# Two-instruction subtractions on GpSimd and new instruction orders in an attention and mixture-of-experts block

## The chip, the cores and the metric

One Trainium2 chip, all 8 cores. Every core runs the same program on its own 512 of the 4096 tokens, with all the weights, and the cores don't talk to each other. The metric is the device time in microseconds (us) of the slowest core.

## What is computed

One transformer block in float32. Attention here mixes the 16 heads of one token (16 x 16 scores for each token), not tokens with each other. The second half is a gated network: a shared expert of 352 rows, and 16 experts of 176 rows, of which a router picks 4 for each token.

```python
x = x + attn(layernorm(x))          # x: 4 x 1024 tokens, 256 wide
x = x + ffn(layernorm(x))
# attn: qkv = x @ W_qkv; scores[t] = q[t] @ k[t].T / 4 (16 x 16 heads), softmax, @ v[t]; @ W_out + b_out
# ffn:  scores = sigmoid(x @ gate_w.T); best 2 of 4 groups of experts, best 4 experts in them, weights normalised
h1 = einsum('td,eid->tei', xt, W1); h3 = einsum('td,eid->tei', xt, W3)
g  = silu(h1) * h3 * combine[:, :, None]
y  = einsum('tei,edi->td', g, W2)
z  = (silu(xt @ Ws1.T) * (xt @ Ws3.T)) @ Ws2.T
return y + z
```

## The kernel before

A core's 512 tokens are four tiles of 128 (`t` is 0 to 3). Each float32 matrix is split into a high part (a copy in the type fp32r) and a low part (the value minus its high part), and each product is three: high x high, high x low, low x high.

**Weights.** All weights of a core lie side by side in 18 thousand columns and come in by 25 DMAs on SP's queue. They are split in 43 pieces of mostly 512 columns, in order: pieces 0 and 1 are W_q and W_k, 2 is W_v, 3 is W_out, 4 the router (32 columns), 5 to 10 the first group of expert rows, 11 to 16 the second and so on to 42. ScalarE copies the high part (`split_piece` of `scalar`, L227), GpSimd subtracts the low part (L411), and VectorE does so for the pieces named in `LO_ON_VECTOR` (L97, L465). `wait_split` (L195) lets TensorE wait until enough pieces are done.

**Attention of a tile** runs through all engines: `statistics`, `moments`, `variance` on VectorE, `inverse_deviation` on GpSimd (L417), `normalised` on VectorE, `n1_transposed` on TensorE, `n1_hi` and `n1_lo` (high part on ScalarE, low part on VectorE), `queries_keys` and `values` on TensorE, `queries_keys_out` and `values_out` on ScalarE, `qk_transposed` and `v_transposed` on VectorE (L530, L538), `dots` and `v_grouped` on TensorE, `maximum`, `shift`, `score_transposed` on VectorE (L543, L548, L554), `softmax_exp` on ScalarE, `attended` on TensorE, `divided` on VectorE (L561 to L567), `att_transposed`, `att_hi`, `att_lo`, `projection`, `residual`.

**Router and experts.** A second norm (`n2_transposed`, `n2_hi`, `n2_lo`) feeds `router`, `router_exp` on ScalarE and `routing`, 15 short dependent steps on VectorE (L587 to L623). The expert rows are cut in 7 groups for each tile: five of 512 rows, one of 384, one of 224. With `k` counting 28 (tile, group) pairs: `up(k, 0)` and `up(k, 1)` on TensorE make h1 and h3, `silu(k)` on ScalarE, `gated(k)` on VectorE, `g_transposed(k)` on TensorE, `g_split(k)` on ScalarE, `g_rest(k)` on VectorE, `down(k)` on TensorE. `up(k + 1, 0)` needs `silu(k)` done, because there is one h1 bank; `silu(k + 1)` needs `g_transposed(k)` done, because there is one buffer g.

**The order** of all this is written out by hand, one list for each engine (L296 to L402 ScalarE, L437 to L456 GpSimd, L656 to L797 VectorE, L947 to L1098 TensorE). Each engine runs its list in order; a step that waits holds up everything behind it on its engine. Exp and Silu need different tables of ScalarE: going from one to the other costs an `ACT_TABLE_LOAD`.

Of the kernel before, what the change touches and what calls it, by code (L numbers as in the profile page):

```python
# [19 lines left out]
F32 = mybir.dt.float32  # L20
F32R = mybir.dt.float32r
ALU = mybir.AluOpType
# [74 lines left out]
LO_ON_VECTOR = {1, 3, 11, 13, 22, 35}  # L97


def build(nc, x, weights, b_out, out):  # L100
    with ExitStack() as ctx:
# [119 lines left out]
        def _(act):  # L221
# [76 lines left out]
            split_piece(2, 3, 4, 5)  # L298
            queries_keys_out(0)
            split_piece(6)  # L300
            values_out(0)
            split_piece(7, 8, 9, 10, 11)
            values_grouped(0)
            split_piece(12, 13, 14, 15)
            softmax_exp(0)
            split_piece(16)
            n1_hi(1)
            split_piece(17, 18, 19, 20)
            n1_hi(2)
            split_piece(21)  # L310
            queries_keys_out(1)
            split_piece(22)
            n1_hi(3)
            split_piece(23)
            values_out(1)
            split_piece(24)
            att_hi(0)
            split_piece(25, 26, 27, 28, 29, 30)
            values_grouped(1)
            split_piece(31, 32, 33)  # L320
            softmax_exp(1)
            split_piece(34)
            n2_hi(0)
            split_piece(35)
            queries_keys_out(2)
            split_piece(36)
            values_out(2)
            split_piece(37)
            silu(0)
            router_exp(0)  # L330
            split_piece(38, 39)
            att_hi(1)
            split_piece(40, 41, 42)
            values_grouped(2)
            g_split(0)
            silu(1)
            g_split(1)
            silu(2)
            softmax_exp(2)
            queries_keys_out(3)  # L340
            g_split(2)
            silu(3)
            n2_hi(1)
            g_split(3)
            silu(4)
            router_exp(1)
            g_split(4)
            silu(5)
            silu(6)
            g_split(5)  # L350
            att_hi(2)
            silu(7)
            g_split(6)
            values_out(3)
# [4 lines left out]
            softmax_exp(3)  # L359
            n2_hi(2)  # L360
            g_split(9)
            silu(10)
            router_exp(2)
            g_split(10)
            silu(11)
            values_grouped(3)
            g_split(11)
            silu(12)
            silu(13)
            g_split(12)  # L370
            att_hi(3)
            silu(14)
            g_split(13)
            g_split(14)
            silu(15)
            g_split(15)
            silu(16)
            n2_hi(3)
            g_split(16)
            silu(17)  # L380
            router_exp(3)
# [3 lines left out]
            silu(19)  # L385
            silu(20)
            g_split(19)
            silu(21)
# [16 lines left out]
        def _(pool):  # L405
            tt = nc.gpsimd.tensor_tensor

            def split_piece(*pieces):
                for k in pieces:
                    pool.wait_ge(piece_hi, k + 1)  # L410
                    tt(w_lo[:, piece_cols(k)], unsplit(k), w_hi[:, piece_cols(k)].bitcast(F32),  # L411
                       ALU.subtract).then_inc(piece_lo_p, 1)
# [25 lines left out]
            split_piece(0, 2)  # L438
            add_bias(0)
            split_piece(4, 5, 6, 7, 8)  # L440
            inverse_deviation(0, 1)
            split_piece(9, 10)
            inverse_deviation(0, 2)
            add_bias(1)
            split_piece(12)
            inverse_deviation(0, 3)
            add_bias(2)
            split_piece(14)
            add_bias(3)
            split_piece(15, 16, 17, 18, 19, 20, 21)  # L450
            inverse_deviation(1, 0)
            split_piece(23, 24, 25, 26, 27, 28, 29, 30, 31, 32, 33, 34)
            inverse_deviation(1, 1)
            split_piece(36, 37, 38, 39, 40, 41, 42)
# [4 lines left out]
        def _(dve):  # L459
# [200 lines left out]
            split_piece(1)  # L660
            n1_lo(0)
            split_piece(3)
            qk_transposed(0)
            statistics(0, 1)
            v_transposed(0)
            moments(0, 1)
            statistics(0, 2)
            maximum(0)
            variance(0, 1)
            shift(0)  # L670
            moments(0, 2)
            score_transposed(0)
            normalised(0, 1)
            variance(0, 2)
# [3 lines left out]
            split_piece(11)  # L678
            n1_lo(1)
            normalised(0, 2)  # L680
            split_piece(13)
            normalised(0, 3)
            n1_lo(2)
            divided(0)
            n1_lo(3)
            qk_transposed(1)
            att_lo(0)
            v_transposed(1)
            maximum(1)
            residual(0)  # L690
            shift(1)
            statistics(1, 0)
            score_transposed(1)
            moments(1, 0)
            variance(1, 0)
            split_piece(22)
            normalised(1, 0)
            n2_lo(0)
            divided(1)
            qk_transposed(2)  # L700
            v_transposed(2)
            routing(0, *range(15))
            att_lo(1)
            gated(0)
            maximum(2)
            residual(1)
            g_rest(0)
            gated(1)
            statistics(1, 1)
            shift(2)  # L710
            moments(1, 1)
            score_transposed(2)
            variance(1, 1)
            g_rest(1)
            split_piece(35)
            gated(2)
            normalised(1, 1)
            qk_transposed(3)
            g_rest(2)
            gated(3)  # L720
            n2_lo(1)
            g_rest(3)
            gated(4)
            routing(1, *range(15))
            g_rest(4)
            gated(5)
            divided(2)
            gated(6)
            g_rest(5)
            att_lo(2)  # L730
            gated(7)
            g_rest(6)
# [4 lines left out]
            v_transposed(3)  # L737
            finish(0)
            g_rest(7)
            gated(8)  # L740
            normalised(1, 2)
            maximum(3)
            shift(3)
            score_transposed(3)
            g_rest(8)
            gated(9)
            n2_lo(2)
            g_rest(9)
            gated(10)
            routing(2, *range(15))  # L750
            g_rest(10)
            gated(11)
            g_rest(11)
            gated(12)
            divided(3)
            gated(13)
            g_rest(12)
            att_lo(3)
            gated(14)
            g_rest(13)  # L760
            residual(3)
            statistics(1, 3)
            finish(1)
            moments(1, 3)
            variance(1, 3)
            g_rest(14)
            normalised(1, 3)
            gated(15)
            g_rest(15)
            gated(16)  # L770
            n2_lo(3)
            g_rest(16)
            gated(17)
# [364 lines left out]
```

## Time and profile before

| | |
|---|---|
| time, median of 3 runs | 199.29 us (199.19 to 200.67) |
| the profiled execution's own time | 199.24 us |
| its span, first to last instruction, slowest core | 197.5 us (cores 195.3 to 197.5) |
| TensorE busy with products | 163.8 us, 83% |
| VectorE busy | 114.1 us, 58% |
| ScalarE busy | 84.3 us, 43% |
| GpSimd busy | 56.7 us, 29% |
| DMA | 12.22 MB, nearly all of it in the first 44 us |

The profile is of the slowest core of one execution. PE is TensorE (PEld its weight loads), DVE is VectorE, ACT is ScalarE, POOL is GpSimd, SP is the engine that issues the loads. PEclk is the clock that TensorE was granted, as a share of 2.4 GHz: 0.50 is 1.2 GHz. The chain follows the last instruction back to what released it, and so on to the start. `xN` is a count of instructions.

### The profile page before, as it was taken

Reading aid. Unit: us, or ns where it says so; the run is one execution under the profiler, and the core shown is the slowest. Engines: PE = TensorE matmul, PEld = TensorE weight load, DVE = VectorE, ACT = ScalarE, POOL = GpSimd, SP = SyncE. Lnnn points to the kernel's source line nnn. Section 1 sums busy time; section 2 is a strip of 40 time slices with the busy share of each in tenths; the row PEclk is TensorE's granted clock in tenths of the full one; section 3 lists DMA queues with packets and bytes.
Section 4 is the critical chain, followed back from the end, with each engine's and each line's share of the span. In section 5 each row is a group of like instructions: output and inputs, shape, how many; then the busy total and the mean of one; then the engine's idle time right before and its main releaser. Section 6 shows DMA issues by size and latency. Waiting matters only on the chain.

```text
span 197.5 us, 3316 instructions; the slowest of 8 cores (195.3 to 197.5 us)
## 1 busy us (share of the span) xinstructions
PE 163.8 (83%) x1264; PEld 140.9 (71%) x1264; DVE 114.1 (58%) x305; ACT 84.3 (43%) x149; POOL 56.7 (29%) x61
## 2 busy tenths in 40 slices
PE   0264294889929997999999899999997998999982
PEld 0153183768718786999878789988886996888881
DVE  6416986786996894565498274627456423333441
ACT  0628767776934265542225754212255111222210
POOL 6359699929990097000000000001000000000000
PEclk9996558557975999999999999999999999999999
DMA  5999999940000000000000000000000000000000
GB/s 104 188 344 307 278 295 332 328 160 3 0 3 0 0 0 0 3 0 3 2 27 3 0 0 0 3 0 27 3 0 2 2 3 0 27 0 0 3 0 27
DMA packets 4784, 12.22 MB, mean 62 GB/s; under 512 B 640, under 2 KB 1920, under 8 KB 4768
## 3 DMA queue, kind: packets, MB, share of 16 engines
q1 hardware_dynamic: 4720, 11.88, 19.7%
q0 software_dynamic: 48, 0.13, 0.9%
q8 instruction: 10, 0.16, 0.3%
q14 instruction: 6, 0.05, 0.1%
HBM read 11.49 MB, written 0.52 MB: 61 GB/s over the span
## 4 chain that ended last, share of the span: by engine, by line
PE 70%; DVE 9%; ACT 8%; DMA 5%; issue 4%; SPq 2%; ACTq 0%; DVEq 0%
PE h L807 31%; PE y L941 19%; PE gps L924 6%; DMA loaded<-weights 5%; PE scores L807 5%; ACT L285 3%; PE scores L855 3%; PE pa L807 3%; PE ops L876 2%; ACT g L285 2%; SPq L206 2%; DVE work L530 1%; DVE work L548 1%; PE pa L818 1%; ACT w_hi L227 1%
## 5 line engine op out<-in xcount | busy, mean ns | idle before, releaser
L807 PE MATMUL h<-w_hi,xt 128*128 128x512 f32 (+2 forms) x224 | 67.8, 388 | 4.2 <-ACT g L285 4.1
L411 POOL TENSOR_TENSOR w_lo<-loaded,w_hi 128x512 fp32r<-128x512 f32 (+3 forms) x37 | 46.1, 1273 | 6.0 <-ACT w_hi L227 6.0
L807 PEld LDWEIGHTS h<-w_hi,xt 128*128 128x128 f32 x224 | 37.8, 191 | 11.6 <-ACT g L285 5.4
L292 ACT ACTIVATE g_hi<-gps 128x512 fp32r<-128x512 f32 (+2 forms) x28 | 15.4, 551 | 64.9 <-PE gps L924 64.9
L645 DVE TENSOR_TENSOR g_lo<-gps,g_hi 128x512 fp32r<-128x512 f32 (+2 forms) x28 | 17.7, 632 | 32.1 <-ACT g_hi L292 32.1
L807 PE MATMUL h<-w_lo,xt 128*128 128x512 f32 (+2 forms) x112 | 32.6, 372 | 0.0
L637 DVE SCALAR_TENSOR_TENSOR g<-g,comb,h 128x176 f32<-128x176 f32 (+6 forms) x88 | 25.1, 342 | 12.8 <-ACT g L285 9.2
L941 PE MATMUL y<-w_hi,g_hi 128*128 128x256 f32 (+1 forms) x100 | 28.7, 287 | 1.5 <-DVE g_lo L645 1.4
L941 PE MATMUL y<-w_lo,g_hi 128*128 128x256 f32 (+1 forms) x100 | 28.1, 281 | 0.0
L941 PE MATMUL y<-w_hi,g_lo 128*128 128x256 f32 (+1 forms) x100 | 28.1, 281 | 0.0
L227 ACT ACTIVATE w_hi<-loaded 128x512 fp32r<-128x512 f32 (+3 forms) x43 | 24.2, 606 | 6.1 <-DMA loaded<-weights 5.9
L417 POOL TENSOR_TENSOR rstd<-var,neg_half 128x1 f32<-128x1 f32 x8 | 4.8, 604 | 72.4 <-DVE var L500 72.4
L285 ACT ACTIVATE g<-h 128x512 f32<-128x512 f32 (+2 forms) x28 | 15.3, 546 | 20.7 <-PE gps L924 20.6
L807 PEld LDWEIGHTS h<-w_lo,xt 128*128 128x128 f32 x112 | 20.6, 191 | 3.5
L941 PEld LDWEIGHTS y<-w_hi,g_hi 128*128 128x128 f32 (+1 forms) x100 | 18.8, 188 | 3.4 <-DVE g_lo L645 2.5
L941 PEld LDWEIGHTS y<-w_lo,g_hi 128*128 128x128 f32 (+1 forms) x100 | 18.8, 188 | 0.7
L941 PEld LDWEIGHTS y<-w_hi,g_lo 128*128 128x128 f32 (+1 forms) x100 | 18.9, 189 | 0.0
L924 PE MATMUL gps<-ident,g 128*128 128x128 f32 (+1 forms) x100 | 15.9, 278 | 0.0
L807 PE MATMUL scores<-w_hi,nt 128*128 128x512 f32 (+1 forms) x32 | 11.5, 467 | 3.7 <-DVE nt L512 2.8
L924 PEld LDWEIGHTS gps<-ident,g 128*128 128x128 f32 (+1 forms) x100 | 12.1, 142 | 0.5
L807 PEld LDWEIGHTS scores<-w_hi,nt 128*128 128x128 f32 x32 | 7.8, 267 | 5.8 <-DVE w_lo L465 3.2
L855 PE MATMUL scores<-work 32*64 32x64 f32 x256 | 7.3, 269 | 5.3 <-DVE work L530 4.9
(93 smaller groups left out, 184.4 us busy)
## 6 DMA issues: line engine op xcount, KB each, us to landing
loaded<-weights SPq DMA_DIRECT2D x18, 512.0 KB, 17.3
loaded<-weights SPq DMA_DIRECT2D x4, 256.0 KB, 6.1
out<-xs SPq DMA_DIRECT2D x4, 128.0 KB, 1.7
xs<-x SPq DMA_DIRECT2D x1, 384.0 KB, 9.1
loaded<-weights SPq DMA_DIRECT2D x1, 192.0 KB, 15.7
xs<-x SPq DMA_DIRECT2D x1, 128.0 KB, 2.9
bias<-b_out POOLq DMA_DIRECT2D x1, 128.0 KB, 6.8
loaded<-weights SPq DMA_DIRECT2D x1, 128.0 KB, 19.9
```

Of the source, the lines that this page charges most:

```text
L206: sp.dma_start(loaded[k][:], weights[:, LOAD_AT[k]:LOAD_AT[k + 1]]).then_inc(load_in[k], 16)
L227: copy(w_hi[:, piece_cols(k)], unsplit(k), ACT.Copy).then_inc(piece_hi, 1)
L285: copy(g[:, :n], h1[:, :n], ACT.Silu).then_inc(silu_done, 1)
L292: copy(g_hi[:r, :n], gps[:r, :n], ACT.Copy).then_inc(ghi_done, 1)
L411: tt(w_lo[:, piece_cols(k)], unsplit(k), w_hi[:, piece_cols(k)].bitcast(F32), ALU.subtract).then_inc(piece_lo_p, 1)
L417: tt(rstd[:, i:i + 1], var[:, i:i + 1], neg_half[:], ALU.pow).then_inc(n_rstd[norm], 1)
L637: last = vec.scalar_tensor_tensor(g[:, c0:c1], g[:, c0:c1], comb[t][:, e:e + 1], h3[:, c0:c1], ALU.mult, ALU.mult)
L645: vec.tensor_tensor(g_lo[:r, :n], gps[:r, :n], g_hi[:r, :n].bitcast(F32), ALU.subtract).then_inc(glo_done, 1)
L807: last = mm(to, left(lp, k), right(rp, k), start=(n == 0 and k == 0), stop=(n == 2 and k == KD - 1))
L855: last = mm(scores[64 * u:64 * u + 64, at:at + ROWS64], qkvt[quarter, 0, four, :], qkvt[quarter, 1, four, :], start=True, stop=True)
L924: last = nc.tensor.transpose(gps[:r, j * P:(j + 1) * P], g[:, j * r:(j + 1) * r], ident[:])
L941: last = mm(y[:, :D], gp[:r, rows], wp[:r, w], start=(grp == 0 and j == 0 and m == 0), stop=(grp == GROUPS - 1 and j == c - 1 and m == 2), ...
```

## The change

GpSimd's subtraction of a piece becomes two instructions, one for each half of its columns (256 of 512), of which only the second raises the semaphore. `LO_ON_VECTOR` changes, still 6 of 43 pieces. All four lists are put in another order. Nothing else changes: the same steps run, with the same sizes, and SP's list of loads is the same.

```diff
-LO_ON_VECTOR = {1, 3, 11, 13, 22, 35}
+LO_ON_VECTOR = {10, 34, 35, 36, 37, 40}
...
 # GpSimd, split_piece
-                    tt(w_lo[:, piece_cols(k)], unsplit(k), w_hi[:, piece_cols(k)].bitcast(F32),
-                       ALU.subtract).then_inc(piece_lo_p, 1)
+                    cols, half = piece_cols(k), (PIECE_AT[k + 1] - PIECE_AT[k]) // 2
+                    tt(w_lo[:, cols][:, :half], unsplit(k)[:, :half], w_hi[:, cols][:, :half].bitcast(F32), ALU.subtract)
+                    tt(w_lo[:, cols][:, half:], unsplit(k)[:, half:], w_hi[:, cols][:, half:].bitcast(F32),
+                       ALU.subtract).then_inc(piece_lo_p, 1)
```

The lists around the steps that the prediction speaks of, one step to a line joined by commas (`a > b` is the order before, then after):

```text
ScalarE before: split 0 1, n1_hi(0), split 2 3 4 5, queries_keys_out(0), split 6, values_out(0), split 7..11, values_grouped(0), ...
ScalarE after:  split 0 1, n1_hi(0), split 2, queries_keys_out(0), split 3, values_out(0), split 4..9, values_grouped(0), ...
ScalarE before: ... n2_hi(0), split 35, queries_keys_out(2), split 36, values_out(2), split 37, silu(0), router_exp(0), split 38 39,
                att_hi(1), split 40 41 42, values_grouped(2), g_split(0), silu(1), ...
ScalarE after:  ... queries_keys_out(2), softmax_exp(1), values_out(2), n2_hi(0), split 32..35, router_exp(0), split 36, silu(0),
                att_hi(1), split 37..40, values_grouped(2), g_split(0), silu(1), ...
Exp among Silu before: silu 0 | router 0 | silu 1 2 | softmax 2 | silu 3 4 | router 1 | silu 5..9 | softmax 3 | silu 10 | router 2 |
                silu 11..17 | router 3 | silu 18..27
Exp among Silu after:  router 0 | silu 0 1 2 | softmax 2 | silu 3..6 | router 1 | silu 7..13 | router 2 | silu 14 15 | softmax 3 |
                silu 16..20 | router 3 | silu 21..27
GpSimd after:   inverse_deviation(0,0), split 0 1, add_bias(0), split 2 3 4, inverse_deviation(0,1), split 5..8, inverse_deviation(0,2),
                add_bias(1), inverse_deviation(0,3), split 9, add_bias(2), add_bias(3), split 11..18, inverse_deviation(1,0),
                split 19..33 38 39 41 42, inverse_deviation(1,1), ...
VectorE after:  ... n1_lo(2), qk_transposed(1), divided(0), n1_lo(3), v_transposed(1), maximum(1), att_lo(0), shift(1), residual(0),
                statistics(1,0), moments, variance, score_transposed(1), normalised(1,0), qk_transposed(2), n2_lo(0), v_transposed(2),
                divided(1), routing(0), gated(0), att_lo(1), maximum(2), g_rest(0), gated(1), shift(2), score_transposed(2), g_rest(1),
                gated(2), split 34 35 36 37, g_rest(2), gated(3), split 40, g_rest(3), gated(4), residual(1), ...
TensorE before: ... up(0,0), router(0), up(0,1), up(1,0), att_transposed(1), dots(2), v_grouped(2), projection(1), g_transposed(0), up(1,1),
                up(2,0), down(0), g_transposed(1), up(2,1), queries_keys(3), up(3,0), down(1), g_transposed(2), up(3,1), ...
TensorE after:  ... router(0), up(0,0), up(0,1), att_transposed(1), up(1,0), dots(2), v_grouped(2), g_transposed(0), up(1,1),
                up(2,0), down(0), g_transposed(1), up(2,1), up(3,0), down(1), g_transposed(2), up(3,1), down(2), up(4,0),
                g_transposed(3), up(4,1), projection(1), down(3), up(5,0), ...; up(7,1), g_transposed(6), attended(2), queries_keys(3), up(8,0), ...
TensorE, end:   before up(26,1), up(27,0), down(25), g_transposed(26), up(27,1); after up(26,1), down(25), g_transposed(26), up(27,0), up(27,1)
```

## Rows read from the trace of the kernel before

**Rows 1.** Windows by stage: each engine's busy time (instructions), PEclk, DMA share, GB/s.
```profile
45.00:64.77 19.77, 15.02 (x151) 11.93 (x149) 14.88 (x36) 12.00 (x21) 14.15 (x12) 0.78 0.01 2
64.77:88.98 24.21, 23.12 (x170) 20.67 (x171) 17.35 (x55) 11.60 (x16) 8.99 (x8) 1.00 0.00 1
88.98:197.50 108.52, 101.61 (x728) 89.14 (x726) 51.98 (x164) 33.91 (x61) 1.10 (x2) 1.00 0.02 6
```
**Rows 2.** The chain, first part: start us, us, what.
```profile
5.02 9.32 DMA loaded<-weights
...
14.90 0.59 ACT work L241
...
16.41 1.05 DVE work L530
...
41.50 4.18 PE scores L807 x12
```
**Rows 3.** Timeline of TensorE: the first products of `queries_keys(0)`.
```profile
9.29 1.19 PE L807 MATMUL scores<-w_hi,nt 128*128 128x512 f32 x2 [2.82 <-DVE nt L512]
```
**Rows 4.** The chain from the first Silu to `up(2, 0)`.
```profile
48.99 1.28 ACT L285
...
61.22 0.87 PE gps L924 x4
...
62.73 1.28 ACT L285
...
64.77 1.62 PE h L807 x6
```
**Rows 5.** Windows of VectorE alone: `n1_lo(2)` to `gated(0)`, `routing(0)`, `routing(1)`.
```profile
30.62:60.24 29.62, 24.29 (x50) 0.72 0.38 127
52.41:59.18 6.77, 6.19 (x22) 0.85 0.01 2
83.09:86.24 3.15, 2.57 (x22) 1.00 0.00 0
```
**Rows 6.** Timeline of VectorE: one instruction without GpSimd at work, one beside it.
```profile
42.99 0.68 DVE L465 TENSOR_TENSOR w_lo<-loaded,w_hi 128x512 fp32r<-128x512 f32 x1
...
69.51 1.47 DVE L465 TENSOR_TENSOR w_lo<-loaded,w_hi 128x512 fp32r<-128x512 f32 x1
```
**Rows 7.** Timeline of GpSimd: instructions of 256 and of 512 columns.
```profile
25.12 0.73 POOL L424 TENSOR_TENSOR xs<-xs,bias 128x256 f32<-128x256 f32 x1
25.80 1.72 POOL L411 TENSOR_TENSOR w_lo<-loaded,w_hi 128x512 fp32r<-128x512 f32 x1
...
28.06 0.81 POOL L424 TENSOR_TENSOR xs<-xs,bias 128x256 f32<-128x256 f32 x1
...
69.15 1.28 POOL L411 TENSOR_TENSOR w_lo<-loaded,w_hi 128x512 fp32r<-128x512 f32 x1
70.39 1.74 POOL L411 TENSOR_TENSOR w_lo<-loaded,w_hi 128x512 fp32r<-128x512 f32 x1
```
**Rows 8.** The chain from `up(2, 0)` on, one row for each kind of step.
```profile
69.64 1.39 PE scores L807 x6
71.03 1.39 PE h L807 x6
72.42 1.42 PE y L941 x12
73.83 0.45 PE gps L924 x4
...
81.82 0.57 PE pa L807 x6
...
86.45 1.08 PE ops L876 x32
```
**Rows 9.** Waits of TensorE from 64 us on: total us, times, longest.
```profile
PE h L807 <- ACT g L285: 4.1, 5, 1.2
PE y L941 <- DVE g_lo L645: 1.4, 2, 0.9
```

More of the change, by code:

```diff
@@ L336, in _ @@
             silu(1)
+            split_piece(41, 42)
             g_split(1)
@@ L385, in _ @@
             silu(19)
+            n2_hi(3)
             silu(20)
             g_split(19)
+            router_exp(3)
             silu(21)
@@ L736, in _ @@
             variance(1, 2)
[L737 to L740, printed above, removed]
             normalised(1, 2)
[L742 to L752, printed above, removed]
             g_rest(11)
             gated(12)
-            divided(3)
+            n2_lo(2)
+            g_rest(12)
             gated(13)
-            g_rest(12)
-            att_lo(3)
+            routing(2, *range(15))
+            v_transposed(3)
+            maximum(3)
+            g_rest(13)
             gated(14)
-            g_rest(13)
-            residual(3)
-            statistics(1, 3)
+            shift(3)
+            g_rest(14)
             finish(1)
[L764 to L767, printed above, removed]
+            score_transposed(3)
             gated(15)
@@ L770, in _ @@
             gated(16)
-            n2_lo(3)
+            divided(3)
             g_rest(16)
             gated(17)
-            routing(3, *range(15))
+            att_lo(3)
             g_rest(17)
             gated(18)
+            residual(3)
+            statistics(1, 3)
+            moments(1, 3)
+            variance(1, 3)
+            normalised(1, 3)
             g_rest(18)
             gated(19)
+            n2_lo(3)
+            g_rest(19)
             gated(20)
-            g_rest(19)
+            routing(3, *range(15))
             gated(21)
@@ L957, in _ @@
             n1_transposed(3)
+            dots(1)
             att_transposed(0)
-            dots(1)
+            v_grouped(1)
             projection(0)
-            v_grouped(1)
             queries_keys(2)
@@ L979, in _ @@
             up(2, 1)
-            queries_keys(3)
             up(3, 0)
@@ L984, in _ @@
             up(3, 1)
-            n2_transposed(1)
+            down(2)
             up(4, 0)
-            down(2)
             g_transposed(3)
             up(4, 1)
-            router(1)
+            projection(1)
             down(3)
@@ L994, in _ @@
             up(5, 1)
-            attended(2)
+            n2_transposed(1)
             down(4)
@@ L1004, in _ @@
             g_transposed(6)
-            projection(2)
+            attended(2)
+            queries_keys(3)
             up(8, 0)
-            values(3)
             down(6)
@@ L1010, in _ @@
             up(8, 1)
-            dots(3)
             up(9, 0)
@@ L1020, in _ @@
             up(10, 1)
-            router(2)
+            att_transposed(2)
             up(11, 0)
@@ L1025, in _ @@
             up(11, 1)
-            v_grouped(3)
+            projection(2)
             down(10)
@@ L1030, in _ @@
             up(12, 1)
-            attended(3)
+            n2_transposed(2)
             down(11)
@@ L1040, in _ @@
             g_transposed(13)
-            projection(3)
+            dots(3)
+            v_grouped(3)
             up(15, 0)
@@ L1049, in _ @@
             up(16, 1)
-            n2_transposed(3)
+            attended(3)
             up(17, 0)
@@ L1054, in _ @@
             up(17, 1)
-            router(3)
+            att_transposed(3)
             up(18, 0)
@@ L1059, in _ @@
             up(18, 1)
+            projection(3)
+            down(17)
             up(19, 0)
-            down(17)
             g_transposed(18)
             up(19, 1)
+            n2_transposed(3)
+            down(18)
             up(20, 0)
-            down(18)
             g_transposed(19)
+            router(3)
             up(20, 1)
```

153 lines of the change are left out of this document (75 added, 78 removed).

## Prediction

> **What bounds the kernel now.** I read the windows by stage first. From 88.98 us on TensorE is busy 101.6 of 108.5 us at full clock: that stage is a queue of products, and only its few waits can go. From 64.77 to 88.98 it idles 1.1 of 24.2 us. From 45 to 64.77 it idles 4.8 us and its clock is 0.78, so part of the stretch ran at 1.2 GHz [rows 1]. So what can be gained lies before about 65 us: the earlier the stream of expert products gets going, the earlier all ends. A time gained there is kept if the stream needs no new waits, because the stream is work and not waiting.
>
> Next, the chain of waits, to see what holds the start. At the very start it is a transfer that lands at 14.34, then ScalarE's copy `queries_keys_out(0)` at 14.90, then VectorE's transposes to 17.46 [rows 2]. The products that this copy takes had begun at 9.29 [rows 3], so the copy was late for another reason: pieces 3, 4 and 5 stand ahead of it on ScalarE, and piece 5 is the transfer. Later the chain shows three table loads of 1.28 us on ScalarE, the first at 48.99, the last at 62.73, around `silu(0)`, `router_exp(0)` and `silu(1)`; between the second and the third lies VectorE's `routing(0)`, and `g_transposed(0)` ends at 62.09 [rows 4].
>
> Then VectorE alone. From `n1_lo(2)` to the end of `gated(0)` it is busy 24.3 of 29.6 us. In that stretch `routing(0)` takes 6.77 us; the same 15 steps of tile 1, when GpSimd has nothing to do, take 3.15 [rows 5]. The reason can be read from one instruction: VectorE's subtraction of a piece takes 0.68 us alone and 1.47 us where it begins 0.36 us into a GpSimd instruction; it ends at 70.98, after GpSimd's one [rows 6, 7]. VectorE waits for GpSimd's whole instruction, and GpSimd for VectorE's: its next 512 columns took 1.74 instead of 1.28 [rows 7]. The Trainium skill (SBUF — State Buffer, "Who interferes with whom") says the same: two engines share a pair of ports, which is held for a whole instruction, and the second to issue blocks until the first has finished. The rows agree, with 1.47 against 0.68.
>
> **The change, part by part.**
>
> *Two halves.* A 256-column GpSimd instruction has 0.73 and 0.81 us in its rows, and the next one starts 0.68 after it; a 512-column one is followed after 1.24 (69.15 to 70.39) [rows 7]. I take the spacing, 0.69, so a piece costs 1.38 instead of 1.24; the upper bound is two of 0.81, 1.62, and the lower 1.24, if the second half adds nothing. The Trainium skill (Perfetto Trace Analysis, "GPSIMD Engine Instruction") holds a reported GpSimd span to be unreliable and wants the spacing of starts; by the spans of 0.73 a piece would be 1.46, and eight pieces in a row 0.6 us more. 37 pieces make GpSimd some 5 us busier. What hides that: from 27 us it does pieces 11 to 18 ahead of `inverse_deviation(1, 0)`, 8 x 1.38 = 11.0, so to 38 or 38.5; VectorE has the variance at about 38.8 and wants the result at 40. Slack about 0.8; at 1.62 the path gets 1.1 us longer. After that 19 pieces end near 69 with VectorE's turns between, and `up(6, 1)`, which needs the next to last, comes at 78: slack 9 us.
>
> *Start.* `queries_keys_out(0)` now stands behind piece 2 only, so it starts when the products end. Pieces 0 and 1 now follow each other on GpSimd instead of running on two engines: 0 to 1.4 us later, taken 0.7. Six products of 512 columns at the slow pace take 2.8 (4.18 us for six of 512 and six of 256 [rows 2]): 9.29 + 0.7 + 2.8 = 12.8 against 14.90, 2.1 earlier. On the way to `n1_lo(2)` one copy of 0.59 now stands ahead of `n1_hi(2)`, which leaves 1.5: 29.1 instead of 30.62.
>
> *VectorE to `gated(0)`.* The same steps as before, but without `split_piece(22)` (0.7) and `att_lo(1)` (0.4), in an order in which the next step is nearly always ready: `dots(1)` and the other TensorE and ScalarE steps fall beside VectorE's work. I keep a wait of 0.5 for `projection(0)` and the 0.6 of gaps inside `routing` (3.15 less 2.57 busy [rows 5]). Halved instructions halve the waits: of `routing(0)`'s 3.6 us above the free-running 3.15, 2.1 stay and 1.5 go (bounds: nothing goes, or all 3.6), and 0.4 goes from `normalised(1, 0)`. 24.3 + 0.6 + 0.5 - 0.7 - 0.4 - 1.5 - 0.4 = 22.4, so `gated(0)` ends at 51.5. TensorE itself reaches `g_transposed(0)` near 51.7, so a still shorter `routing` would bring nothing. I take 52.0 for its start, against 61.22.
>
> *Table loads.* `router_exp(0)` now follows another Exp, and `silu(1)` another Silu: two of three loads go, the third (ahead of `silu(0)`) ends some 3 us before `routing(0)` does. From `g_transposed(0)` (0.45, full clock [rows 8]) `g_split` takes 0.64 (62.09 to 62.73) and `silu(1)` with its hand-over 0.76 (64.01 to 64.77) [rows 4]: `up(2, 0)` at 53.9 instead of 64.77, 10.9 earlier.
>
> *From `up(2, 0)` to `up(6, 0)`.* Before, 24.2 us. `queries_keys(3)`, `router(1)` and `attended(2)` move to later: less 1.39 + 0.57 + 1.08 = 3.04 [rows 8]. The idle 1.1 goes too [rows 1]. `projection(1)` moves in: half a `queries_keys`, 0.7. Added is a new wait. VectorE now subtracts pieces 34 to 37 in one go behind `gated(2)`, from about 59.8, while GpSimd is at work. Each waits for a half (0.69) and then runs 0.57 (70.41 to 70.98 in the rows): 4 x 1.26 = 5.0, to 64.9. Queued behind it are `g_rest(2)` (another 0.7, 65.6), and behind that `down(2)` on TensorE. From 53.9, three `up` halves, `down(0)`, `g_transposed(1)` and so on [rows 8] bring TensorE to `down(2)` at 63.3: it stalls 2.3 (bounds: 0.1 if the four run unhindered, 4.6 if each waits for both halves). 24.2 - 3.04 - 1.1 + 0.7 + 2.3 = 23.1, so `up(6, 0)` at 77.0 instead of 88.98: 12.0 earlier, with 3.04 of work still to do.
>
> *The rest.* Waits of h products for `silu` make 4.1 us from 64 us on [rows 9], about 2.6 of it after 88.98. The new order puts `attended(2)` and `queries_keys(3)` (2.5 us) behind the table load of router 1, and `dots(3)` and `v_grouped(3)` behind that of router 2. Softmax 3 and router 3 keep some 0.7 and 0.6. That saves 1.25. At the end `up(27, 0)` moves behind `g_transposed(26)`, 0.67 us of work beside `g_split(26)` and `g_rest(26)`, where TensorE waited 0.9 [rows 9]: 0.65 saved. Together 1.9.
>
> *Sum.* -12.0 + 3.04 - 1.9 = -10.9. My chain adds durations without gaps up to 53.9; at some nine hand-overs of 0.07 that is 0.6 too good. -10.3: the span goes from 197.5 to 187.2. The profiled execution took 199.24, 1.74 outside the span, and lies 0.05 below the median of 199.29, so 187.2 + 1.74 = 189.0.
>
> **Rivals.**
>
> *A: halves don't shorten VectorE's waits*, because GpSimd's second half takes the ports again before VectorE gets them. Then `routing(0)` stays at 6.77 (+1.5), the four subtractions cost 2.3 more, `normalised(1, 0)` 0.4: 193. For it: the two are queued back to back. Against: in the rows VectorE got its turn at the first boundary (70.41).
>
> *B: the clock.* If the products between 44 and 52 us run at 1.2 GHz, as part of the stretch did before [rows 1], TensorE reaches `g_transposed(0)` some 4.5 us later: 193.5. Against: TensorE has work with hardly a gap from 37.5 us on.
>
> *C: table loads are not covered*: three more loads of 1.28 and a Silu each stall the stream, 6 us: 195.
>
> *D, slower: GpSimd becomes the bound.* 26 of its pieces lie between 27 us and the piece that `up(6, 1)` needs, at 68 by my price. For a time over 199 they must be 21 us later, 0.8 each, so 2.2 us a piece. If a half cost as much as a whole (1.24, 2.48 a piece), that piece lands at 97 and the end is near 207. Against it: every 256-column row is at 0.73 to 0.81.
>
> *E: no change in the end*, if several of A to C come together and the deferred 3 us too finds no gap.
>
> **Chances and range.** The forecast, 185.5 to 192: 0.66. A 0.12, B 0.06, C 0.06, E 0.05, D 0.04, and 0.01 for still less than 185.5. The lower end takes the four subtractions without hindrance (-2.2) and no lost hand-overs (-0.6), rounded down to 185.5. The upper end takes in A, B and GpSimd at 1.62 a piece: 194. That holds 0.84. Faster by over 1% (under 197.3; about 1% is what a measurement of this kernel can tell from no change) is 0.91, within 1% 0.05, slower 0.04.
>
> **What the profile after would show.** `queries_keys_out(0)` (L241) at 12 to 13 us; `dots(0)` at 15 to 16; GpSimd 256-column rows every 0.69 us; `routing(0)` near 5.3 us; `g_transposed(0)` near 52; six table loads for Silu instead of seven and no load between `router_exp(0)` and the Exp before; VectorE's four subtractions as a block of 5 us near 60, TensorE waiting about 2 us behind it; `up(6, 0)` near 77; GpSimd done before 72. It is wrong if TensorE waits for GpSimd anywhere, if `routing(0)` is still above 6.5, or if the waits after 77 us sum to more than before.

## The result and the profile after

The changed kernel takes 205.36 us (204.41 to 207.87), 1.027 times the kernel before [1.0202, 1.0338]: slower, where 189.0 was forecast. Ratios, here and below, leave out executions that were slow as a whole (here the 207.87). The spans of the cores show at once that this isn't one story. Profiled execution, span of each core:

```profile
core 0: 193.8 us, clock 0.925
core 1: 192.1 us, clock 0.929
core 2: 202.6 us, clock 0.941
core 3: 192.6 us, clock 0.925
```

The other four are at 192.1 to 194.1. So seven cores are some 3 us faster than before (195.3 to 197.5), and one is 10 us behind them and sets the time. In the four timed executions that was core 2, 2, 6 and 3: not a bad core, but a thing that happens to one core at a time.

The chain of core 2 (start us, us, what) shows where it is lost; [rows 2] and [rows 4] are its counterparts before:

```profile
38.28 0.52 POOL rstd L415
38.79 0.03 issue
38.82 17.82 DVE xm L504
56.64 0.04 issue
56.68 0.69 PE pa L812 x2
...
92.20 0.67 PE h L801 x6
```

One VectorE instruction, `normalised(1, 0)` (L504, 256 columns, 0.37 us by itself), took 17.8 us. TensorE had no product in that time, and `up(6, 0)` came at 92.20 instead of 89.14 on the chain before. GpSimd's timeline on the same core shows what it waited for:

```profile
38.23 0.55 POOL L415 TENSOR_TENSOR rstd<-var,neg_half 128x1 f32<-128x1 f32 x1
38.75 0.73 POOL L408 TENSOR_TENSOR w_lo<-loaded,w_hi 128x256 fp32r<-128x256 f32 x1
39.43 0.73 POOL L409 TENSOR_TENSOR w_lo<-loaded,w_hi 128x256 fp32r<-128x256 f32 x1
40.11 0.73 POOL L408 TENSOR_TENSOR w_lo<-loaded,w_hi 128x256 fp32r<-128x256 f32 x1
...
55.75 0.72 POOL L409 TENSOR_TENSOR w_lo<-loaded,w_hi 128x256 fp32r<-128x256 f32 x1
58.39 0.73 POOL L408 TENSOR_TENSOR w_lo<-loaded,w_hi 128x256 fp32r<-128x256 f32 x1 [1.91 <-ACT w_hi L227]
```

A half of a piece begins every 0.68 us, 26 of them in a row, none a hair longer than the others: VectorE, which asked 0.07 us after the first had begun, was passed over at 25 boundaries. It got in at 56.5, when GpSimd ran out of pieces whose high part ScalarE had copied.

On the seven other cores `normalised(1, 0)` took 0.67 to 0.81 us and all went as planned until the first of the four subtractions. The chain of core 1:

```profile
49.57 0.66 PE gps L918 x4
...
57.59 3.55 DVE w_lo L462
61.14 3.21 issue
64.35 1.88 DVE w_lo L462 x3
...
66.98 2.90 PE y L935 x12
...
80.05 0.67 PE h L801 x6
```

Piece 34 was asked for at 57.51 and done at 64.43: 6.9 us, and 6.9 to 7.6 on all seven cores. GpSimd's run of halves ended there (its last one began at 63.28); the three that follow took 1.88 together. So the same thing happens in two places: always at the four subtractions, and now and then 19 us earlier, where it costs more. (The core that lost 17.8 us lost nothing at the second place: GpSimd was idle by then. That is the main reason why the gap between the cores is 10 us and not 17.)

Either wait costs more than the time in which TensorE stands idle, since the granted clock falls in it to 0.50, that is 1.2 GHz, and stays there for some us after the work has begun again. The windows show core 2 behind its wait and core 1 behind the four subtractions (columns as in [rows 1]; on core 1 the clock was 1.00 from 44 to 62 us):

```profile
56.68:62.00 5.32, 5.32 (x44) 4.58 (x45) 5.18 (x10) 3.75 (x8) 2.80 (x4) 0.50 0.01 3
66.98:69.88 2.90, 2.90 (x13) 2.90 (x14) 1.49 (x5) 0.00 (x0) 0.00 (x0) 0.50 0.00 0
```

### The profile page after: what moved, and what is told of

It is laid out like the page before. It is cut to its first block, busy times and chain, and to the rows that moved or that the text cites. A ratio compares the mean times of both kernels' runs of the same rounds, so it can differ in the third digit from the quotient of the medians.

```text
span 202.6 us, 3350 instructions; the slowest of 8 cores (192.1 to 202.6 us)
## 1 busy us (share of the span) xinstructions
PE 160.1 (79%) x1264; PEld 138.2 (68%) x1264; DVE 125.3 (62%) x305; ACT 82.3 (41%) x147; POOL 60.1 (30%) x98
## 4 chain that ended last, share of the span: by engine, by line
PE 66%; POOL 13%; DVE 12%; ACT 5%; issue 2%; DMA 2%; SPq 0%; ACTq 0%
PE h L801 32%; PE y L935 18%; DVE xm L504 9%; PE gps L918 5%; POOL w_lo L409 5%; POOL w_lo L408 5%; PE scores L801 3%; PE pa L801 3%; DMA loaded<-weights 2%; ACT g_hi L292 2%; DVE g_lo L642 2%; PE ops L870 1%; PE scores L849 1%; POOL xs L422 1%; POOL rstd L415 1%
## 5 line engine op out<-in xcount | busy, mean ns | idle before, releaser
L801 PE MATMUL h<-w_hi,xt 128*128 128x512 f32 (+2 forms) x224 | 66.4, 386 | 2.5 <-ACT g L285 2.3
L408 POOL TENSOR_TENSOR w_lo<-loaded,w_hi 128x256 fp32r<-128x256 f32 (+3 forms) x37 | 26.2, 709 | 13.5 <-ACT w_hi L227 13.5
L409 POOL TENSOR_TENSOR w_lo<-loaded,w_hi 128x256 fp32r<-128x256 f32 (+3 forms) x37 | 26.2, 707 | 0.0
L227 ACT ACTIVATE w_hi<-loaded 128x512 fp32r<-128x512 f32 (+3 forms) x43 | 23.7, 605 | 3.7 <-DMA loaded<-weights 3.7
L504 DVE TENSOR_SCALAR xm<-xs,mv,rstd 128x256 f32<-128x256 f32 x4 | 19.0, 4762 | 2.5 <-POOL rstd L415 2.5
L812 PE MATMUL pa<-ident,xm 128*128 128x128 f32 x8 | 1.8, 316 | 18.6 <-DVE xm L504 18.6
L812 PEld LDWEIGHTS pa<-ident,xm 128*128 128x128 f32 x8 | 1.1, 155 | 18.9 <-DVE xm L504 18.8
```

What stands on the lines that cost most here:

```text
L227: copy(w_hi[:, piece_cols(k)], unsplit(k), ACT.Copy).then_inc(piece_hi, 1)
L408: tt(w_lo[:, cols][:, :half], unsplit(k)[:, :half], w_hi[:, cols][:, :half].bitcast(F32), ALU.subtract)
L409: tt(w_lo[:, cols][:, half:], unsplit(k)[:, half:], w_hi[:, cols][:, half:].bitcast(F32), ALU.subtract).then_inc(piece_lo_p, 1)
L504: vec.tensor_scalar((xn, xm)[norm][t % 2][:, :], xs[t], mv[:, i, 0:1], rstd[:, i:i + 1], ALU.subtract, ALU.mult).then_inc(n_out[norm], 1)
L801: last = mm(to, left(lp, k), right(rp, k), start=(n == 0 and k == 0), stop=(n == 2 and k == KD - 1))
```

## The experiments

In the expectations S is the theory that GpSimd's halves, back to back, keep VectorE out; O that the new order alone makes the loss; G that a wait between the two halves lets VectorE in. Line numbers of the changed kernel move by a few in the variants.

### Halves, order, or both

New lists, one instruction for each piece:

```diff
-                    tt(w_lo[:, cols][:, :half], ...)
-                    tt(w_lo[:, cols][:, half:], ...).then_inc(piece_lo_p, 1)
+                    tt(w_lo[:, piece_cols(k)], ...).then_inc(piece_lo_p, 1)
```

> The new lists, but GpSimd subtracts each piece in one instruction of 512 columns as before. Theory S (size): while GpSimd runs 256-column instructions back to back, a VectorE instruction that needs the shared ports can be passed over at every boundary until GpSimd pauses; 512-column ones let it in at their first boundary. S expects no VectorE instruction of this kind over 2 us on any core, cores within 3 us of each other, time 193 to 198. Rival O (order): the new lists put such VectorE instructions into a long unbroken run of GpSimd, and the size of its instructions doesn't matter. O expects the first of the four subtractions to take 6 us or more again, and one core in eight with over 10 us in normalised(1, 0): time 202 or more.

192.71 us, ratio 0.9648 [0.9583, 0.9713], spans 186.6 to 191.1. Nothing like the loss: the longest VectorE instruction beside GpSimd is a subtraction of 2.24 us on one core. The order alone (O) does not make the loss; it brings 3.5%. But this run hardly tests whether whole pieces, too, can keep VectorE out at the second place. On seven cores VectorE asked there during GpSimd's last instruction of the run or behind it, since the run ended earlier (60.9 to 62.7) and VectorE came later (60.7 to 63.7). The core with the 2.24 us is the one that asked before that, at 59.88; it was passed over at the one boundary left and got in when the run ended, at 61.57.

The lists of before, with the two halves:

> The lists of the kernel before, with GpSimd's pieces in two halves: the other part of the change alone. S expects at least one VectorE instruction over 3 us (a subtraction of L465 or a normalised of L507) on at least one core, and a time between 199 and 210. O expects none over 1.5 us and 198 to 200: waits a little shorter, GpSimd 5 us busier under cover.

196.56 us, ratio 0.9846 [0.9796, 0.9896]; no VectorE instruction of this kind over 1.26 us on any core. So the halves alone do not make it either (S falls in its plain form); they bring 1.5%. In these lists the subtractions and `normalised(1, 0)` ask at most 6.2 us after GpSimd last stood still. So each part of the change is a gain, and only together are they a loss.

### A pause at the first place, and a gap in every piece

GpSimd, having delivered the deviation, waits until VectorE has used it:

```diff
             inverse_deviation(1, 0)
+            pool.wait_ge(n_out[1], 1)
```

> The changed kernel with one wait more: after inverse_deviation(1, 0) GpSimd waits until normalised(1, 0) is done. S and O both expect that instruction at 0.41 us on every core, cores within 3 us of each other, the slowest span 193 to 195 and the time 195 to 197, GpSimd some 1 us later; the four subtractions still take 7 to 9 us. If one core is still 8 us or more behind the others, the long instruction is not what sets the time.

196.86 us, ratio 0.9819 [0.9783, 0.9856]; spans 193.0 to 195.4. `normalised(1, 0)` takes 0.37 to 0.41 on all cores and no core falls behind: the 10 us of the one core were this instruction. The first of the four subtractions still takes 7.6 to 8.3 us on all eight cores.

The second half waits for the first by a semaphore:

```diff
-                    tt(w_lo[:, cols][:, :half], ..., ALU.subtract)
+                    tt(w_lo[:, cols][:, :half], ..., ALU.subtract).then_inc(half_lo, 1)
+                    halves.append(k)
+                    pool.wait_ge(half_lo, len(halves))
```

> The changed kernel, but the second half of each piece waits on a semaphore that the first half raises. Rival G (gap): VectorE is passed over because the second half has no wait of its own and follows without a gap; G expects no VectorE instruction over 1.5 us, cores within 3 us, time 190 to 195. S in its plain form expects starvation as in the changed kernel unless the gap is long: first of the four subtractions 4 us or more, time 200 to 206.

192.69 us, ratio 0.9619 [0.9566, 0.9673], and VectorE gets in everywhere; its four subtractions on core 0:

```profile
59.72 4.20 DVE L465 TENSOR_TENSOR w_lo<-loaded,w_hi 128x512 fp32r<-128x512 f32 x4
```

G holds: the same instructions in the same order, and what decides is whether GpSimd stands still in between. The price is in the spacing of GpSimd's halves, 0.69 and 0.80 in turn instead of 0.69 and 0.69.

### One stop instead of 37: where must it stand?

One wait of GpSimd for its own last subtraction, about 1 us ahead of VectorE's request, or 1.5 us behind it:

```diff
-            split_piece(19, ..., 31, 32, 33, 38, 39, 41)
+            split_piece(19, ..., 31)
+            pool.wait_ge(piece_lo_p, 31)
+            split_piece(32, 33, 38, 39, 41)
```

> The changed kernel, in which GpSimd waits for its own last subtraction once, just ahead of piece 32 (about 56.3 us), some 1.2 us before VectorE asks for its first of four subtractions (57.5). Theory K (a run of GpSimd's instructions that goes on unbroken for long leaves no moment between two of them; a wait for its own end makes it start afresh): the first of the four takes under 1.5 us on most cores, and the four together 4 to 6 us. Theory Gap (VectorE gets in only where GpSimd stands still while VectorE is waiting): the first still takes over 6 us on nearly all cores, as in the changed kernel (6.9 to 8.7). Both: normalised(1,0), 17 us earlier, is untouched, so one core may still lose 10 to 18 us there.

205.33 us, since on core 3 `normalised(1, 0)` again took 17.81. On the seven others no instruction is over 1.25 us, the four subtractions take 4.4 together, and the spans are 185.3 to 187.1. VectorE needs no gap while it waits; a gap a little earlier does. Theory Gap falls.

> The changed kernel, in which GpSimd waits for its own last subtraction once, just ahead of piece 38 (about 59.1 us), when VectorE has been waiting for its first of four subtractions since about 57.5. Theories Gap and K alike: the first subtraction ends at about 59.9 to 60.5 instead of 64.4, so it takes 2 to 3 us, not 7 to 8; the three that follow take 1 us each beside GpSimd if K is right (it has started afresh), and one of them waits until GpSimd's run ends (over 2 us) if Gap is right. A theory that the order of the lists alone makes the loss says that nothing changes: over 6 us.

193.91 us; the first subtraction takes 2.2 to 2.9 us on seven cores, until the stop, and the three behind it about 1.1 each. On one core it got in ahead of the stop, at the first boundary. After one gap the two engines take turns by themselves.

Is it the moment at which VectorE asks? In the runs so far it asked 0.41 to 0.48 us after a start of GpSimd where it was passed over, and 0.3 where it was not (but for that one core, let in at 0.44). Short instructions ahead of the four subtractions shift it (on top of the pause at `normalised(1, 0)`):

```diff
+            for i in range(1):
+                vec.reciprocal(pad[i][:], rden[:])
             split_piece(34, 35, 36, 37)
```

> The run with the pause at normalised(1,0), and one reciprocal of 128x16 on VectorE (0.25 us in the trace, its result is read by nobody) ahead of its four subtractions. Without it VectorE asks for the first of them 0.41 to 0.47 us after an instruction of GpSimd has begun, on all 8 cores, and it takes 7.6 to 8.3 us. Theory Phase (it is passed over because it asks just ahead of the moment, about 0.5 us after the start, in which GpSimd's instruction is through with the memory; normalised(1,0), asked at 0.2 to 0.5, ended at 0.88 each time): the request comes at about 0.65 and the first takes under 1.5 us on most cores; the time falls to 192 to 194.5 us. Theory K (GpSimd's run has gone on unbroken for 18 us and leaves no moment): still over 6 us on nearly all cores, time 196 to 198.

> As the run with one reciprocal, with two ahead of the four subtractions. Theory Phase: the request comes at about 0.85 us after a start of GpSimd, 0.15 us after the next one, and the first takes 0.9 to 1.5 us on most cores. Theory K: over 6 us on nearly all cores.

> As the run with one reciprocal, with three ahead of the four subtractions: the request comes at about 1.05 to 1.15 us after a start of GpSimd, 0.36 to 0.46 us after the next one, so about where it was without any. Theory Phase: over 6 us again on most cores where the request falls between 0.40 and 0.48 (under 1.5 where it falls earlier). Theory K: over 6 us on nearly all cores in all three runs. If it is over 6 us in none of the three, it is neither: then any instruction between gated(2) and the subtraction is the cure.

With one, two and three of them VectorE asked 0.59 to 0.65, -0.03 to 0.03 and 0.10 to 0.15 us from a start of GpSimd, and the first subtraction took 7.4 to 8.1, 7.3 to 8.1 and 7.2 to 7.9 us. The times are 0.9829 of before [0.977, 0.9888], 197.61 and 195.47 us: no cure, so the idea that any instruction in between would help falls. The moment alone does not decide either: in the eleven runs with the pause, the multiplication of `divided(1)` (256 columns) asked 0.40 to 0.48 us after a start on 45 cores, 4 us after the pause, and got in at the first boundary each time (0.55 to 0.64 us). But no late request without a fresh stop came at 0.16 to 0.40, where all those behind a stop lie. Theory Phase falls as the only cause; as a part of it, it is not excluded.

Is it the length of VectorE's instruction? It too subtracts in halves:

> The run with the pause at normalised(1,0), in which VectorE too subtracts each of its pieces in two instructions of 256 columns. Theory L (the length of VectorE's instruction decides): normalised(1,0), 256 columns and 0.37 us, got in on 7 of 8 cores in the changed kernel, so the eight halves take under 1.2 us each and none over 3. Theory K: the first half of piece 34 still takes over 6 us on nearly all cores.

197.26 us. Theory L falls; core 3, where the first half waits and the rest run at full speed:

```profile
56.94 8.01 DVE L464 TENSOR_TENSOR w_lo<-loaded,w_hi 128x256 fp32r<-128x256 f32 x1
64.87 0.41 DVE L466 TENSOR_TENSOR w_lo<-loaded,w_hi 128x256 fp32r<-128x256 f32 x1
```

The other candidate is how long GpSimd has gone on without a stop (theory K). The same single stop ahead of piece 30, 27 or 23, with the pause at `normalised(1, 0)`:

> The run with the pause at normalised(1,0) (39.6 us), and GpSimd waits once more for its own last subtraction, just ahead of piece 30 (about 53.5 us), 4 us before VectorE asks for the first of its four subtractions (57.5). Theory K (how long GpSimd has gone on without standing still decides): the later this last stop, the surer VectorE gets in: at 1.2 us it did on 7 of 7 cores, at 18 us on 0 of 8. At 4 us: under 1.5 us on most cores. Theory L (what decides is that a subtraction of 512 columns, 0.57 to 0.68 us, does not fit between two instructions of GpSimd): the stop does nothing unless it is just ahead, so over 6 us on most cores.

> As the run with the stop 4 us before, with the stop just ahead of piece 27 (about 49.4 us), 8 us before the request. Theory K: on some cores in, on some passed over (between 1.5 and 6 us or over 6 us). Theory L: over 6 us on most cores.

> As the run with the stop 4 us before, with the stop just ahead of piece 23 (about 43.9 us), 13.6 us before the request. Theory K: mostly passed over (over 6 us on 5 cores or more), as with 18 us. Theory L: the same. If it is in on most cores here and at 8 and 4 us, it isn't the length of the run but what happened in the stretch between 39.6 and 43.9 us.

189.23, 190.59 and 196.35 us. The stop costs 0.1 us of GpSimd's time; here is the one ahead of piece 23 on core 0 (the spacing is 0.81 once, then 0.69 again), and behind it VectorE's four subtractions 12.2 us later:

```profile
43.92 0.73 POOL L409 TENSOR_TENSOR w_lo<-loaded,w_hi 128x256 fp32r<-128x256 f32 x1
44.73 0.73 POOL L408 TENSOR_TENSOR w_lo<-loaded,w_hi 128x256 fp32r<-128x256 f32 x1
45.42 0.74 POOL L409 TENSOR_TENSOR w_lo<-loaded,w_hi 128x256 fp32r<-128x256 f32 x1
```
```profile
56.94 10.10 DVE L465 TENSOR_TENSOR w_lo<-loaded,w_hi 128x512 fp32r<-128x512 f32 x4
```

Between the stops ahead of 23 and of 27 lies `routing(0)` with small VectorE instructions that did get in. Two more runs test whether that is the cause (theory E): VectorE subtracts piece 34 already behind `gated(1)`, once with the stop ahead of piece 23, once without it.

```diff
             gated(1)
+            split_piece(34)
 ...
-            split_piece(34, 35, 36, 37)
+            split_piece(35, 36, 37)
```

> The run with the stop ahead of piece 23 (43.9 us), in which VectorE subtracts piece 34 already after gated(1), at about 51.5 us: 7.7 us after GpSimd's stop, with routing(0) at 44 to 49 us between the two; pieces 35 to 37 stay at 57.5. Theory K (the length of GpSimd's unbroken run decides, the bound lying between 8.1 and 13.6 us): piece 34 takes under 1.5 us on most cores. Theory E (something between 43.9 and 49.4 us, such as the small instructions of routing that got in there, brings the two engines into a step in which VectorE is passed over): over 3 us on most cores, until GpSimd's run ends at 60 or later.

> As the run before, with GpSimd's last stop at 39.6 us (the pause at normalised(1,0) alone), so that the subtraction of piece 34 at about 51.5 us comes 12 us after it. Theory K: between the run lengths that did (8.1) and did not (13.6) let VectorE in; over 3 us on some cores at least. Theory E: over 3 us on most cores, in this run and the one before alike.

199.59 and 200.43 us, both set by cores that were passed over at this place until GpSimd's run ended (12.3 us, and 12.3 to 13.0). With the stop that was one core of eight, without it four. Core 0 and core 7 of the run with the stop, the same subtraction at the same time:

```profile
53.52 0.73 DVE L465 TENSOR_TENSOR w_lo<-loaded,w_hi 128x512 fp32r<-128x512 f32 x1
```
```profile
53.48 12.29 DVE L465 TENSOR_TENSOR w_lo<-loaded,w_hi 128x512 fp32r<-128x512 f32 x1
```

The seven cores that got in have spans of 182.8 to 185.5. Put together, with the time since GpSimd last stood still, and with the moment of the request counted from GpSimd's last start, both read from the timelines of each core:

| run | since the stop | moment | request at | passed over |
|---|---|---|---|---|
| stop ahead of piece 30 | 2.4 to 3.1 us | 0.29 to 0.32 us | 57 to 59 us | 0 of 8 cores |
| stop ahead of piece 27 | 6.6 to 7.3 | 0.28 to 0.32 | 57 to 60 | 0 of 8 |
| stop ahead of 23, early request | 7.5 to 8.2 | 0.54 to 0.58 | 52 to 54 | 1 of 8 |
| stop ahead of piece 23 | 12.2 to 12.9 | 0.42 to 0.48 | 57 to 59 | 8 of 8 |
| pause at `normalised`, early request | 13.2 to 13.9 | 0.53 to 0.59 | 52 to 55 | 4 of 8 |
| pause at `normalised` | 17.9 to 18.7 | 0.41 to 0.48 | 57 to 59 | 8 of 8 |

E falls in the form in which it was put (over 3 us on most cores in both early requests), since most of `routing(0)` lies between stop and request in the third row and seven cores got in. That a stop shortly ahead of the request lets VectorE in is shown. That the length of the run decides is not, for three reasons.

- The moment changes with the stop: the one ahead of piece 27 or 30 moves GpSimd's later starts by 0.1 us, and every late request that came at 0.28 to 0.33 was let in. The stop ahead of piece 23 comes before most of `routing(0)` and leaves the moment where it was without it.
- The last two rows are not unbroken runs. The multiplication of `divided(1)` holds GpSimd up once on each core at 43 to 46 us (a spacing of 0.87 to 0.91 us, 1.0 where the stop ahead of 23 coincides). Counted from there the table has one order, without the odd fifth row: nobody is passed over up to 7.5 us, 5 of 12 cores at 8.2, all 16 at 12.2 to 12.9. That speaks for length, but it was read afterwards and no run tests it.
- In the changed kernel `normalised(1, 0)` got in on seven of eight cores at 38 to 39 us, though GpSimd had not stood still since about 16 us. By length alone it should have fared worst, unless the one-column instruction ahead of it counts as a stop.

So length, moment, or both: open.

### What the kernel is worth with VectorE let in

All VectorE subtractions but one given to GpSimd, so that VectorE asks for none in the long run; with whole pieces, and with the gap in each:

```diff
-LO_ON_VECTOR = {10, 34, 35, 36, 37, 40}
+LO_ON_VECTOR = {10}
```

> The new lists with whole pieces of 512 columns, and pieces 34 to 37 and 40 given to GpSimd too (it takes 19 to 42 in order), so that VectorE asks for no subtraction while GpSimd runs except piece 10. GpSimd ends its run at about 61 + 4.5 x 1.25 = 66.6 us. If the four subtractions of VectorE cost the path what they take (4 us, of which about 2 on the path): 190 to 191.5 us against 192.7 with them. If GpSimd becomes what TensorE waits for (the lower parts of pieces 41 and 42 too late): 193 to 196.

> The two instructions per piece with the second waiting for the first, and pieces 34 to 37 and 40 given to GpSimd too. GpSimd's run lasts about 5 x 1.49 = 7.5 us longer, to about 68 us. If VectorE's four subtractions (61.0 to 65.2) cost the path about 2 us: 190 to 191.5 us against 192.7 with them; if GpSimd becomes what TensorE waits for: 193 to 196. Either way no instruction of VectorE over 1.5 us (theory G: a wait between the halves lets VectorE in).

191.83 us, 0.9578 [0.9522, 0.9634], and 195.66 us, 0.9795 [0.9705, 0.9885]. With whole pieces GpSimd is done at 67 to 69 us; the time is 0.9 us below that of whole pieces with VectorE's four subtractions, and the intervals of the two ratios overlap, so what those cost there is not measured. With the gaps its run lasts to 75.7 on core 0, and the chain there is GpSimd alone from 39.8 us to that point: `inverse_deviation(1, 1)`, which the second router waits for, stands behind it in its list. So GpSimd can become the bound (rival D), at a piece of 1.5 us and five more pieces.

And the pause and the one stop ahead of piece 30, timed:

> The pause at normalised(1,0) and the stop ahead of piece 30, the kernel of the run with the stop 4 us before, now timed: no instruction of VectorE over 1.5 us beside GpSimd on any core, and 188.5 to 191 us (189.23 in the one look).

188.72 us (188.44 to 189.32), ratio 0.9449 [0.9411, 0.9486], the fastest of all: two waits on GpSimd turn a loss of 2.7% into a gain of 5.5%. No VectorE instruction of this kind is over 1.25 us on any core. GpSimd and VectorE beside each other on core 4, where the halves get longer only while VectorE takes its turns:

```profile
55.99 0.73 POOL L409 TENSOR_TENSOR w_lo<-loaded,w_hi 128x256 fp32r<-128x256 f32 x1
56.80 0.73 POOL L408 TENSOR_TENSOR w_lo<-loaded,w_hi 128x256 fp32r<-128x256 f32 x1
...
59.58 0.75 POOL L408 TENSOR_TENSOR w_lo<-loaded,w_hi 128x256 fp32r<-128x256 f32 x1
60.27 1.20 POOL L409 TENSOR_TENSOR w_lo<-loaded,w_hi 128x256 fp32r<-128x256 f32 x1
61.43 1.19 POOL L408 TENSOR_TENSOR w_lo<-loaded,w_hi 128x256 fp32r<-128x256 f32 x1
```
```profile
59.89 4.42 DVE L465 TENSOR_TENSOR w_lo<-loaded,w_hi 128x512 fp32r<-128x512 f32 x4
```

## Why the prediction was wrong

**The step that failed** is one clause: of the four subtractions, "each waits for a half (0.69) and then runs 0.57", and with it the 0.4 that was to go at `normalised(1, 0)`. Both take for granted that VectorE gets in at GpSimd's first boundary. It took 8.7 us for the four (57.51 to 66.24 on core 1) instead of 5.0, and 17.8 for the one instruction on the core that sets the time. With it a term was put at nothing, the clock behind such a wait: from `down(2)` to `up(6, 0)` core 1 takes 13.07 us, the first 2.9 of them at 0.50, and the kernel with the two waits 11.67 at 1.00. That is 1.4 of the 3.05 us by which core 1 is late at `up(6, 0)`.

**The row behind it** was the subtraction that began 0.36 us into a GpSimd instruction and got its turn at the next boundary, at 70.4 [rows 6, 7]. The rows around it on GpSimd, in the kernel before, would have warned:

```profile
68.63 0.55 POOL L417 TENSOR_TENSOR rstd<-var,neg_half 128x1 f32<-128x1 f32 x1 [9.48 <-DVE var L500]
69.15 7.51 POOL L411 TENSOR_TENSOR w_lo<-loaded,w_hi 128x512 fp32r<-128x512 f32 x6
```

GpSimd had just been idle for 9.5 us. The row shows a run 0.4 us old, and the forecast used it for one that had not stood still for 41 us and more. The changed lists are what puts a subtraction of VectorE deep into GpSimd's run; before, all of them were asked where GpSimd stood still or at most 3.1 us after it had.

**Rival A** named the mechanism (GpSimd's second half takes the ports again before VectorE gets them) and had 0.12. Its price, 193, supposed that a wait would stay as long as one piece. On seven cores that is near what came (192 to 194 in span, against 191.3 for 193 less the 1.74 outside the span); no rival let a wait run over many instructions, and so none reached 205. D, the one slower rival, stayed out: TensorE waits for GpSimd's low parts for 2.9 to 3.6 us, all of it at the first `queries_keys` and `values`, before 14 us.

**The other steps**, read from core 1 of the changed kernel and from the slowest core of the kernel with the two waits, which removes nothing but the failed step:

| step | forecast | changed, core 1 | with two waits, core 4 |
|---|---|---|---|
| `queries_keys_out(0)` | 12.8 us | 11.98 | 12.46 |
| `routing(0)` | 5.3 | 4.9 | 4.9 |
| `g_transposed(0)` | 52.0 | 49.57 | 51.97 |
| `up(2, 0)` | 53.9 | 51.7 | 54.1 |
| four subtractions | 5.0 | 8.7 | 4.4 |
| `down(2)` | 65.6 | 66.98 | 65.06 |
| `up(6, 0)` | 77.0 | 80.05 | 76.73 |
| span | 187.2 | 192.1 | 187.2 |
| time | 189.0 | 205.36 (core 2) | 188.72 |

(`routing(0)` is from 43.94 to 48.8 and from 46.34 to 51.20; `up(2, 0)` is half of the row of 2.90 behind `g_transposed(0)`.) The chain rows of core 4 that it is read from:

```profile
51.97 0.66 PE gps L921 x4
...
65.06 1.66 PE y L938 x12
...
76.73 0.67 PE h L804 x6
```

So on this core the start, the halved waits of `routing(0)`, the table loads and the stream up to `down(2)` were sized within 1 us, and `routing(0)` a little too long. That `g_transposed(0)` agrees to 0.03 is luck: core 4 is the slowest, and on the other seven it begins at 48.6 to 50.8. The last stage was off: from `up(6, 0)` to the end 110.5 us against 108.5 before [rows 1], where 3.04 of deferred work less 1.9 of saved waits made 109.7. The waits fell by 0.4 only (6.9 us of idle TensorE before, 6.5 now), and the work grew by 2.4. The difference of 0.8 was covered by the 0.6 kept back for hand-overs, which up to `up(6, 0)` were not there, and by an `up(6, 0)` 0.3 earlier.

```profile
45.00:54.00 9.00, 8.35 (x101) 6.43 (x100) 8.34 (x29) 7.00 (x15) 9.00 (x14) 1.00 0.00 0
54.00:76.73 22.73, 20.94 (x135) 18.52 (x135) 17.02 (x36) 9.04 (x14) 15.84 (x21) 1.00 0.01 1
76.73:187.20 110.47, 103.97 (x770) 91.73 (x769) 56.75 (x187) 37.24 (x65) 1.09 (x2) 1.00 0.02 6
```

These are the windows by stage of that kernel, columns as in [rows 1]. The granted clock is 1.00 from 45 us on, so rival B (1.2 GHz between 44 and 52 us) did not come, on core 1 of the changed kernel neither; it was 0.78 before. On core 2 the clock did fall there, with TensorE idle in the wait.

**The rule cited.** The prediction found the Trainium skill (SBUF — State Buffer, "Who interferes with whom") and the rows of one mind: the second engine to issue blocks until the first has finished. For one instruction against one the rows after agree too. For one against a queue the measurement differs: VectorE stayed blocked while GpSimd finished 26 instructions, and the measurement decides.

## What to carry to other kernels

Cutting GpSimd's instructions shorter need not let VectorE in sooner: in a long run of GpSimd without a stop it can be passed over until the run ends. Shortly ahead of a place where VectorE needs such a shared turn in the middle of a long run, put one wait of GpSimd. Here the wait for its own last instruction cost 0.1 us and worked up to 7 us ahead of the request, and not 12 us ahead; the pause until `normalised(1, 0)` was done cost 0.6 to 1.0 us. A wait read from one row holds for the state that the row is from: see how long the other engine had been running. And look at every core's span before the page of one: the first symptom here was a single core.

## What was not expected of the hardware

VectorE's instruction can be passed over 25 times in a row, 17.8 us, by GpSimd instructions of 0.68 us; two cores in two executions show the same 17.81. One stop of GpSimd, seen as a spacing of 0.8 instead of 0.69, undid it on all cores when it came up to 7.3 us ahead of the request. Once VectorE is in, the two alternate (halves every 1.15 us), and no subtraction queued right behind is passed over.

Why a stop helps is not shown by any run. The Trainium skill (GPSIMD Engine Reference, the box "Consecutive Pool instructions are not a barrier between Q7 cores") says that GpSimd's cores each go on to the next instruction when their own share is done, and that a wait on an instruction's semaphore gates on all of them. Cores that drift apart in a long run and are brought together by a wait could be behind it; that is a guess, and no view here looks inside GpSimd.

Also open: why `normalised(1, 0)`, which comes right behind a GpSimd instruction of one column, is passed over on one core and gets in on the seven others; whether whole pieces keep VectorE out as well in a long run; and why other VectorE instructions of the same stretch (43 to 49 us) got in on cores that were to be passed over at 57. That one-column instruction may itself act as a stop. It wasn't tried.
